# Attention and gated FFN on one core: earlier issue of the first loads, and the two paths of TensorE in the other order

**Profiler page.** The page is one execution under the profiler, slowest core; times in us unless marked ns, Lnnn a source line. Parts: engine busy times, 40 slices in busy tenths (PEclk is TensorE's granted clock), DMA queues, the critical chain, the costliest instruction groups (busy, mean ns, idle before and its releaser), DMA issues.

```text
span 400.1 us, 7907 instructions
## 1 busy us (share of the span) xinstructions
PE 354.2 (89%) x2975; PEld 276.3 (69%) x2976; DVE 265.3 (66%) x522; ACT 179.2 (45%) x384; POOL 116.2 (29%) x123
## 2 busy tenths in 40 slices
PE   1999989999999999999999999799999999984541
PEld 0687877789788799789689888699755365342320
DVE  1767888308898346899453988865367456138996
ACT  1375555631654432564441456721141122139892
POOL 1220623162424030434130243802000100008784
PEclk9999999999999999999999999999999999996555
DMA  6965040000020000020000011193750000101333
GB/s 220 336 160 123 4 180 2 1 2 2 2 75 0 2 1 0 0 74 0 0 0 2 2 56 52 28 393 116 309 219 2 2 0 2 41 2 42 87 98 103
DMA packets 6850, 27.36 MB, mean 68 GB/s; under 512 B 1190, under 2 KB 1318, under 8 KB 5278
## 3 DMA queue, kind: packets, MB, share of 16 engines
q1 hardware_dynamic: 6814, 26.90, 19.9%
HBM read 23.58 MB, written 3.28 MB: 67 GB/s over the span
## 4 chain that ended last, share of the span: by engine, by line
PE 59%; DVE 16%; ACT 13%; issue 8%; POOL 3%; DVEq 0%; DMA 0%; ACTq 0%; POOLq 0%
PE ps_mm L487 34%; PE ps_mm L858 5%; PE ps_heads L910 4%; PE ps_heads L886 3%; PE ps_heads L621 3%; DVE kv_arena L1487 3%; DVE probs_t L1485 2%; ACT c_arena L1320 2%; DVE probs_t L1495 2%; ACT kv_arena L1088 2%; ACT kv_arena L1045 2%; PE ps_pv L635 2%; ACT kv_arena L1079 2%; DVE kv_arena L1841 2%; PE ps_heads L607 1%
## 5 line engine op out<-in xcount | busy, mean ns | idle before, releaser
L1902 POOL TENSOR_TENSOR kv_arena<-kv_arena,probs_t 100x720 f32<-100x720 f32 x32 | 45.6, 1427 | 76.8 <-DVE probs_t L1500 75.6
L1079 ACT ACTIVATE kv_arena<-kv_arena 100x720 f32<-100x720 f32 x32 | 25.6, 801 | 62.1 <-DVE kv_arena L1487 62.1
L487 PE MATMUL ps_mm<-c_arena,wkv_arena 128*128 128x360 f32 x128 | 43.1, 475 | 0.0
L1870 POOL TENSOR_TENSOR ctx_l<-c_arena,ctx_h 128x384 fp32r<-128x384 f32 (+5 forms) x24 | 16.0, 696 | 56.4 <-ACT ctx_h L1056 56.4
L1495 DVE TENSOR_REDUCE probs_t<-kv_arena 100x8 f32<-100x720 f32 x32 | 28.7, 896 | 4.0 <-ACT kv_arena L1079 4.0
L1485 DVE TENSOR_REDUCE probs_t<-ps_heads 100x8 f32<-100x720 f32 x32 | 28.9, 902 | 3.7 <-PE ps_heads L607 3.6
L487 PEld LDWEIGHTS ps_mm<-c_arena,wkv_arena 128*128 128x128 f32 x128 | 23.1, 192 | 11.1 <-issue 1.3
L1487 DVE TENSOR_TENSOR kv_arena<-ps_heads,probs_t 100x720 f32<-100x720 f32 x32 | 29.0, 908 | 1.1
L1508 DVE SCALAR_TENSOR_TENSOR t_arena<-t_arena,ps_mm 128x400 f32<-128x400 f32 x16 | 9.1, 570 | 30.2 <-PE ps_mm L487 30.2
L621 PE MATMUL ps_heads<-ident,kv_arena 100*90 100x100 f32 x256 | 27.4, 249 | 0.8 <-DVE kv_arena L1487 0.4
L1088 ACT ACTIVATE kv_arena<-ps_heads 90x800 f32<-90x800 f32 x32 | 26.6, 830 | 3.0 <-PE ps_heads L621 2.9
(11 more groups left out here) (197 smaller groups left out, 865.4 us busy)
## 6 DMA issues: line engine op xcount, KB each, us to landing
w_arena<-in_d SPq DMA_DIRECT2D x2, 2048.0 KB, 8.0
kv_arena<-in_d SPq DMA_DIRECT2D x2, 2048.0 KB, 11.2
out<-kv_arena SPq DMA_DIRECT2D x16, 200.0 KB
c_arena<-in_ctx_tail SPq DMA_DIRECT2D x4, 720.0 KB, 5.0
x<-in_x SPq DMA_DIRECT2D x1, 2400.0 KB
wkv_arena<-in_wk SPq DMA_DIRECT2D x1, 1024.0 KB, 5.2
a_arena<-in_wq SPq DMA_DIRECT2D x1, 1024.0 KB, 9.9
stage<-in_wv SPq DMA_DIRECT2D x1, 1024.0 KB, 9.9
```

Source lines behind the costliest of these rows:

```text
L487: mm = pe.matmul(ps_mm[bank][0:rows, 0:cols], lhs, rhs, start=(n == 0), stop=(n == len(mats) - 1))
L1079: act.activation(w, w, ACT.Exp, scale=SCALE).then_inc(raised, 1)
L1870: s = pool.tensor_tensor(low, raw, high.bitcast(F32), ALU.subtract)
L1902: pool.tensor_tensor(w, w, inv, ALU.mult).then_inc(divided, 1)
```

**Starting point.**

| | before |
|---|---|
| median of 3 runs | 402.68 us |
| the profiled execution | 401.86 us |
| its span | 400.1 us |
| TensorE busy | 354.2 us, 89% |
| VectorE busy | 265.3 us, 66% |
| ScalarE busy | 179.2 us, 45% |
| GpSimd busy | 116.2 us, 29% |
| bytes moved | 27.36 MB |
| chain that ended last, TensorE's share | 59% |

**Reference program.**

```python
def _L0_xattn_ref(hidden_states, memory_tokens, memory_mask, norm_w, wq, wk, wv, wo, wg):
    x = rmsnorm(hidden_states, norm_w)
    q = (x @ wq.T).reshape(B, L, NH, HD)             # 16 heads of 32
    k = (memory_tokens @ wk.T).reshape(B, M, NH, HD)   # M = 361
    v = (memory_tokens @ wv.T).reshape(B, M, NH, HD)
    attn = jnp.einsum('blhd,bmhd->bhlm', q, k) * scale
    attn = jnp.where(memory_mask[:, None, None, :], attn, -jnp.inf)
    attn = jax.nn.softmax(attn, axis=-1)
    out = jnp.einsum('bhlm,bmhd->blhd', attn, v).reshape(B, L, C) @ wo.T
    return jax.nn.sigmoid(x @ wg.T) * out

def _L0_ffn_ref(x, ...):
    x_norm = layer_norm(x, in_gamma, in_beta)
    thought = x_norm[:, -1, :] @ agg_w + agg_b
    for _ in range(4):
        t = layer_norm(thought, pn_gamma, pn_beta)
        t = jax.nn.gelu(t @ d1_w + d1_b, approximate=False)
        thought = thought + (t @ d2_w + d2_b)
    broadcast = (thought @ bc_w + bc_b)[:, None, :]
    gate = jax.nn.sigmoid(x @ gate_w + gate_b)
    return layer_norm(x + gate * broadcast, out_gamma, out_beta)

x = x + _L0_xattn_ref(_layernorm(x, axis=-1), ctx_2048, mask_BxS2_bk0, ...)
x = x + _L0_ffn_ref(_layernorm(x, axis=-1), ...)
```

**Modification.** SyncE issues the context of group 0, four batches of x, the identity, `wq` and two small tables ahead of its branch, for the tail path in any case. The general path then waits for that context and loads its own over it, so that its key products count one load more. On TensorE the test is turned round: the tail path stands directly behind it, the general path is jumped to. The other engines keep `branch`.

```diff
             sp.dma_start(mask_any[:, :], a["mask"][:, 0:HEAD_ROWS]).then_inc(mask_loaded, 16)
             load_w("wk", wk)
+            load_ctx(tail, 0)
+            for b in range(GB):
+                load_x(b, 1, x_first_loaded[b])
+            sp.dma_start(ident[:, :], a["ident"]).then_inc(ident_loaded, 16)
+            load_w("wq", a_raw)
+            sp.dma_start(vecs[:, :, :], a["vecs"]).then_inc(vecs_loaded, 16)
+            sp.dma_start(pick[:, :], a["pick"]).then_inc(pick_loaded, 16)
 
             def attend(geo):
-                load_ctx(geo, 0)
-                for b in range(GB):
-                    load_x(b, 1, x_first_loaded[b])
-                sp.dma_start(ident[:, :], a["ident"]).then_inc(ident_loaded, 16)
-                load_w("wq", a_raw)
-                sp.dma_start(vecs[:, :, :], a["vecs"]).then_inc(vecs_loaded, 16)
-                sp.dma_start(pick[:, :], a["pick"]).then_inc(pick_loaded, 16)
+                if geo.full:
+                    sp.wait_ge(ctx_loaded, 16)
+                    load_ctx(geo, 0)
                 load_mask_row(geo)
                 load_rest(geo)
...
                 project("k", KD * i + m + 1, P, geo.lot_keys,
                         [(wk[:, k, m * P:(m + 1) * P], ctx_cols(geo, k)) for k in range(KD)],
-                        [(w_loaded["wk"], 16), (ctx_loaded, 16 * i + 16)], first, last, bank)
+                        [(w_loaded["wk"], 16), (ctx_loaded, 16 * (i + (2 if geo.full else 1)))], first, last, bank)
...
-            branch(pe, tail_part, full_part)
+            pe.wait_ge(flag_set, 1)
+            seen = pe.value_load(flag[0:1, 0:1], min_val=0, max_val=1)
+            with pe.If(seen < 1):
+                tail_part()
+            with pe.Else():
+                full_part()
             pe.wait_ge(filled, 2)
```

**Outcome.** About level: a run takes 0.36% more time than it did.

The changed kernel takes 403.67 us (median of 22 runs, 401.85 to 406.71), the kernel before 402.57 us (median of 22, 401.85 to 403.89). The ratio is 1.0036, with a 95% interval of 1.0021 to 1.0052: slower, by about 1.1 us between the medians.

The account below looks back on a forecast made before the run. The prediction took TensorE to bound the start and, around 281 us, the end: 402.7 - 2.5 (earlier start) + 2.0 (end jump) = 402.2 us. Likeliest 402.0, range 399.8 to 404.6.

Parts of the forecast that it names:

- TensorE falls into the tail path, first matmul at about 4.6 us: Kernel start: TensorE no longer jumps to the tail path and multiplies zeros from about 4.6 to 7.2 us, not from 8.94.
- some 4 us: Kernel start: part of TensorE's 5.5 us from mask flag to first matmul, read as the jump across the long general path.
- Context issued at 1.6 us and landed after 6.6 us, at 8.2: Kernel start: context load issued behind the key weights, sharing transfer engines, lands at 8.2 us instead of 10.65.
- 2.5 us gained, and as TensorE is the chain it is kept: Kernel start: key products move from 11.1 to 8.6 us, and the whole gain of about 2.5 us reaches the end.
- hardly pauses: Kernel start: from the key products at 11.08 us TensorE was said to run almost without pause, so it sets the end.
- Query weights move ahead by 2 to 3 us too: Loads at the start: rows of x and query weights were also to come 2 to 3 us earlier.
- The tail path's end jump gives back 1 to 4 us, 2.0 taken: Near 281 us, in the run of 56 products: fetching far code after the tail path costs 1 to 4 us, 2.0 taken.
- The pause ahead of the key products may leave TensorE slow, not added: Kernel start: the loads' gap before the key products may leave TensorE slow for some of them; no size added.

**Why the prediction was wrong.**

The changed kernel takes 1.1 us more (403.67 against 402.57 us), where 402.0 was given as the likeliest (the sum itself gave 402.2) and faster as likelier than slower. The main cause is the jump that TensorE's tail path now ends with, over the long general path: the jump takes 5.31 us, of which queued products cover 3, and TensorE stands still for 2.3 us at 280.4 us, in a run of 56 products that sets the end. With the general path left out on TensorE, and the jump so made short, the jump takes 0.18 us, the pause is gone and the kernel takes 401.28 us beside 402.24 before (ratio 0.9965, 0.9954 to 0.9976). The rest of the change is worth about 1 us; the jump costs more than that.

- "TensorE falls into the tail path, first matmul at about 4.6 us": right, 4.44 instead of 8.94. The jump to the tail path had taken 4.17 us, as the prediction read it ("some 4 us").
- "Context issued at 1.6 us and landed after 6.6 us, at 8.2": right, 6.5 us, and the key products start at 8.26.
- "2.5 us gained, and as TensorE is the chain it is kept": this is the step that failed. The key products start 2.8 us earlier, the query products 1.2 us (21.87 against 23.04), and only that is kept. The prediction took TensorE for the chain because it "hardly pauses" from the key products on; but already in the kernel before, the query products waited for the table `vecs` and the split of `wq` that needs it: `vecs` landed at 18.3 us, the split ended at 22.94, the query products began at 23.04. In the changed kernel these are 17.1, 21.8 and 21.87. From landing to product it is 4.7 us in both. "Query weights move ahead by 2 to 3 us too" is the term that was wrong: `wq` and `vecs` were issued 3.7 us earlier but landed only 1.2 us earlier (16.9 and 17.1 us against 18.1 and 18.3). Holding the later loads back until `wq` was in left `wq` at 12.2 us from issue to landing against 12.4, with the transfer engines nearly idle in the last two us of it; what limits it was not settled.
- "The tail path's end jump gives back 1 to 4 us, 2.0 taken": the mechanism and the place are right. In the changed kernel's trace it is 2.3 us. In two other kernels with the same jump the granted clock fell to 0.50 behind the pause, and the next 24 products took 6.00 and 6.07 us instead of 4.62, 1.4 us more. Over many runs the cost is then larger than in this one trace: by the ratios with and without the long jump, 1.0036 / 0.9965 = 1.007, an estimate of 2.9 us across two chips' runs. With the kept 1.2 us in place of 2.5 and 2.3 in place of 2.0 the sum is 402.6 - 1.2 + 2.3 = 403.7 us.
- "The pause ahead of the key products may leave TensorE slow, not added": it was slow in three of four traces with such a pause. After a pause of 1.2 to 2.8 us the first 16 took 6.89, 7.51 and 7.78 us, after one of 1.1 us (in the changed kernel's own trace) 5.08; with nine matmuls on zeros instead of six and no pause, 5.08. The records of the granted clock, all at 1.00, begin at 12.02, 14.77 and 13.65 us where the products took 6.89, 7.51 and 7.78, that is 3.7 to 5.5 us into them, and at 7.63 and 7.50 us, ahead of the products, where they took 5.08. Half of the time that the products ran ahead of the record is what they took longer (1.8, 2.5 and 2.7 us by this, 1.8, 2.4 and 2.7 measured), as at 1.2 GHz instead of 2.4. Slow key products need not cost anything: with the short jump the query products came at 22.52 us where the key products took 6.89 us and at 21.96 where they took 5.08, but in both TensorE had stood idle for a us or more, and `vecs` had landed 0.6 us later in the first. With the later loads held back they came at 22.58 us, though `vecs` had landed at 17.1 as in the changed kernel, where it was 21.87: there the slow products cost 0.7 us.

Neither half of the change helps alone. TensorE's order alone took 405.39 us beside 402.24 (ratio 1.0068), with slow key products and the long end jump. The earlier loads alone took 403.83 us (ratio 1.0041): TensorE still had to jump to its tail path, the 16 KB of code for it began to arrive at 7.60 us instead of 5.52 with the transfer engines full, and TensorE reached its first matmul at 10.70 us instead of 8.94.

The Trainium skill, "Runtime: NRT & Kernel Launch", section "Instruction fetch mechanics", says that a taken branch whose target lies outside the stretch of code already held must fetch it by DMA before the engine goes on. The traces agree at both ends: on the way in the jump takes 4.17 us with a 16 KB packet of code inside it, against 0.09 us where the tail path stands directly behind the test, and at the end of the tail path 5.31 us against 0.18.

The wide spread of the changed kernel (401.85 to 406.71) goes with the long end jump: without it 15 runs lay between 400.66 and 401.54. No trace of its upper group of runs (405.19 and above) was taken. The kernel with the later loads held back was traced in a run of 405.62 us, and its span is 2.4 us longer than the changed kernel's at 403.23: 0.7 us from slow key products, 0.25 from a longer pause at the end jump and 1.4 from the fallen clock behind it. That the upper group is made of such runs fits this, and is not shown.

**What to carry to other kernels.**

Swapping the two arms of a branch does not take a far jump away: it moves from the way in to the way out, so look at what the engine is doing at both places. Here the way in overlapped with loads that had to land anyway, and the way out lay in the middle of full work. When an engine starts late and then seems to be the chain, follow every other input of its next stages before counting the whole of an earlier start as gain: here the trace of the kernel before already had the wait, as a pause of 0.47 us put down to "issue" while another engine finished 0.1 us ahead of it.

**What the runs showed that was not expected.**

- Not every long jump costs alike. In the kernel before, the jump to the tail path took TensorE 4.17 us, while SyncE issued its first load there 0.2 us after its own branch began. TensorE's jump back over the code of a whole group, which it had just run, took 0.24 us.
- Fetching far code gets slower while loads run: with the first loads issued ahead of the branch, TensorE's jump took 5.97 us instead of 4.17, its first matmul moved from 8.94 to 10.70 us, and the kernel from 402.24 to 403.83 us.
- A pause of 2.3 us in dense work can cost more than itself: in two of three profiles with the long end jump the granted clock read 0.50 for about 3 us behind it, 1.4 us more. In the third it stayed at 1.00.
- At the start the windows print a granted clock of 1.00 throughout, though 16 key products took between 5.08 and 7.78 us. The records of the clock begin later, between 7.5 and 14.8 us; before the first one the spacing of the matmuls tells TensorE's speed and the column does not. The Trainium skill, "TensorE: Matmul & The Clock Gate", Part 1, holds that the slow clock is the default state and that activity releases it. The traces agree as far as they go: the six matmuls on zeros start 0.43 us apart, and the key products 0.60 us apart until the record of the full clock and 0.30 apart after it.
